# Two-part fp32r scores on two row halves of the array, with a reordered fill and key scores ahead of the weighing

**Profile.** The page is one execution under the profiler, slowest core; times in us unless marked ns, Lnnn a source line. Parts: engine busy times, 40 slices in busy tenths (PEclk is TensorE's granted clock), DMA queues, the critical chain, the costliest instruction groups (busy, mean ns, idle before and its releaser), DMA issues.

```text
span 211.2 us, 4737 instructions; the slowest of 8 cores (201.0 to 211.2 us)
## 1 busy us (share of the span) xinstructions
PE 188.5 (89%) x1624; PEld 91.3 (43%) x1625; DVE 162.2 (77%) x437; ACT 145.4 (69%) x216; POOL 133.1 (63%) x154
## 2 busy tenths in 40 slices
PE   2699538999899999998999999999999999988994
PEld 2437314333444435533544355434443343434673
DVE  7636474833389888986898789898999999989613
ACT  4977301452257888887868877888998899999610
POOL 8992210151179999796988996979766766860000
PEclk9969995555599999999999999999999999999967
DMA  5701579762000666051515250515255333000001
GB/s 149 197 0 29 104 204 273 196 193 96 0 3 9 140 216 163 18 146 37 145 33 105 81 154 25 134 56 167 36 162 165 57 143 122 3 0 3 3 0 50
DMA packets 7634, 20.15 MB, mean 95 GB/s; under 512 B 1623, under 2 KB 3291, under 8 KB 7483
## 3 DMA queue, kind: packets, MB, share of 16 engines
q1 hardware_dynamic: 7323, 19.75, 34.5%
q10 hardware_dynamic: 288, 0.10, 0.3%
HBM read 15.85 MB, written 0.46 MB: 77 GB/s over the span
## 4 chain that ended last, share of the span: by engine, by line
PE 52%; DVE 27%; issue 7%; ACT 5%; POOL 3%; DMA 3%; SPq 1%; DVEq 0%; ACTq 0%; POOLq 0%
DVE biased_s L564 14%; PE ps L923 8%; PE ps L883 8%; PE ps L851 7%; PE ps L905 6%; DVE z L582 6%; PE ps L830 4%; PE ps L832 3%; PE ps L831 3%; DMA bias<-bias_rel 3%; PE ps L799 2%; PE ps L872 2%; ACT qs L718 2%; PE ps L1049 2%; DVE ks L597 2%
## 5 line engine op out<-in xcount | busy, mean ns | idle before, releaser
L564 DVE CUSTOM_DVE_ANT_0 biased_s<-ps,bias 128x512 f32<-128x512 f32 x128 | 83.0, 686 | 25.7 <-PE ps L883 24.2
L444 POOL TENSOR_TENSOR z<-st,bias 128x512 f32<-128x512 f32 x66 | 83.8, 1281 | 24.7 <-ACT st L725 22.3
L732 ACT ACTIVATE pT<-z 128x1024 f32<-128x1024 f32 x64 | 67.6, 1063 | 0.2 <-DVE z L582 0.2
L883 PE MATMUL ps<-ks,qs 72*128 72x512 bf16 x128 | 45.4, 410 | 4.6 <-DMA qs<-parts_q 2.4
L725 ACT COPY st<-ps 128x512 f32<-128x512 f32 x66 | 37.8, 587 | 16.7 <-PE ps L905 16.1
L923 PE MATMUL ps<-pT,vu 128*9 128x128 f32 x1024 | 42.0, 274 | 0.6 <-ACT oT L712 0.6
L582 DVE TENSOR_TENSOR z<-ps,bias 128x512 f32<-128x512 f32 x62 | 41.5, 685 | 1.1 <-PE ps L905 0.8
L905 PE MATMUL ps<-qs,ks 98*128 98x512 bf16 x128 | 38.9, 384 | 1.0 <-DVE z L582 0.8
L923 PEld LDWEIGHTS ps<-pT,vu 128*9 128x9 f32 x1024 | 23.9, 90 | 17.5 <-issue 12.3
L883 PEld LDWEIGHTS ps<-ks,qs 72*128 72x128 bf16 x128 | 11.5, 102 | 36.5 <-issue 18.4
L830 PE MATMUL ps<-xh,w1h 128*128 128x512 f32 x32 | 19.2, 600 | 6.2 <-DVE gsig L547 3.8
(11 more groups left out here) (121 smaller groups left out, 179.3 us busy)
## 6 DMA issues: line engine op xcount, KB each, us to landing
bias<-bias_rel SPq DMA_DIRECT2D x16, 704.0 KB, 4.6
ks<-parts_k SPq DMA_DIRECT2D x47, 48.0 KB
w1n<-w1T SPq DMA_DIRECT2D x4, 512.0 KB, 5.3
qs<-parts_q SPq DMA_DIRECT2D x48, 24.0 KB
w2s<-w2T SPq DMA_DIRECT2D x1, 1024.0 KB, 10.7
comb_all<-x_k SPq DMA_DIRECT2D x2, 256.0 KB, 3.5
x_own<-x_q SPq DMA_DIRECT2D x1, 256.0 KB, 5.3
result_dram<-y SPq DMA_DIRECT2D x2, 128.0 KB, 1.7
```

What stands on the lines that cost most here:

```text
L444: nc.gpsimd.tensor_tensor(z[:, k % Z_BUF, n, :], st[:, at % ST_BUF, :], bias[:, (k // QT) % BIAS_BUF, off:off + Q], ALU.add).then_inc(s_ga, 1)
L564: nc.vector.tensor_tensor_reduce(biased_s[:, n, :], ps[:, n, :], bias[:, h % BIAS_BUF, off:off + 512], -1.0, HIGHEST, ALU.add, ALU.min, ne ...
L732: nc.scalar.activation(pT[:, k % PT_BUF, :, :], z[:, k % Z_BUF, :, :], ACT.Exp).then_inc(s_e, 1)
L883: nc.tensor.matmul(ps[:, n, :], qs[0:KC, h % ROWS, t * P:(t + 1) * P], ks[0:KC, h % ROWS, n * 512:(n + 1) * 512], start=True, stop=True).t ...
```

**Timings so far.**

- median of 3 runs: 212.76 us (210.75 to 213.05)
- profiled execution: 213.0 us
- its spans, core 0 to 7: 201.0, 208.6, 211.2, 206.1, 209.4, 207.0, 209.0, 207.2 us
- mean granted clock, core 0 to 7: 0.980, 0.940, 0.911, 0.932, 0.935, 0.926, 0.935, 0.958
- busy on core 2 (span 211.2 us): PE 188.5, VectorE 162.2, ScalarE 145.4, GpSimd 133.1 us
- chain that ended last: PE 52%, DVE 27%, issue 7%, ACT 5%
- mean weight load of a score tile: 102 ns (L883), 98 ns (L905)
- granted clock of core 2, 40 slices: `9969995555599999999999999999999999999967`

**Computes.**

```python
xn = _layernorm(x)
proj = xn @ w_in
k, v, q = split(proj, 3)                     # 16 heads of HD = 8
scores = einsum('bhqd,bhkd->bhqk', q, k) / sqrt(HD) + tisa_bias[h, k - q]
weights = softmax(scores)
out = einsum('bhqk,bhkd->bhqd', weights, v)
a, g = split(out @ w_gate + b_gate, 2)
attn = a * sigmoid(g)

probs = softmax(xn @ router_w.T)             # 8 experts, the top 2 kept
h = einsum('td,eid->tei', xn, w1)
y = silu(h[..., :256]) * h[..., 256:]
ffn = einsum('tei,ehi,te->th', y, w2, combine)
return x + attn + ffn
```

**Modification.**

- q and k are kept as two fp32r parts instead of three bf16 parts. The four products of parts take 32 contracted rows (34 with two rows for the maximum) instead of 72 (98).
- The rows stand twice in `qs` and `ks`, from partition 0 and from partition 64: the lower half holds keys 0 to 511, the upper half keys 512 to 1023. Tile n of a step uses half n, in `scores` and in `key_scores`; a step of key scores now covers key tiles t and t + 4. The maximum is turned and copied for both halves.
- In each step `key_scores` is issued ahead of `weigh`.
- In the fill, only one rest is made of each projection; `gate`/`up` of units 0 and 1 and VectorE's and ScalarE's work on them stand ahead of the steps (unit 1 was in step 0), the later units keep their steps, and so the last starts at step 32 instead of 35. The first head's q rows and bias are issued by SyncE, its k rows by ScalarE's queue. The idle-time matmuls read `pick` instead of a part of k. The high parts of w1 are made some steps sooner.

```diff
@@ -35,8 +35,11 @@
     BW = REL - P
     NPART = 3
     MPART = 2
-    KC = NPART * NPART * HD
-    RPART = KC // NPART
+    HP = 2
+    KC = HP * HP * HD
+    RPART = KC // HP
+    KB = KC + MPART
+    HALF = P // 2
     VC = COL_TILE
     VW = HD + 1
     ROWS = 5
...
@@ -68,12 +68,12 @@
     PATTERN_END = [(V, G_), (V, G_), (V, G_), (V, G_)]
 
 
-    FIRST = [(-1, -1, -1, 0, 0, 4, 5), (0, 0, 1, 1, 1, 4, 6)]
-    LATER = [(k, 1, 1, 1, 2, 3, 5) for k in (2, 4, 6, 8, 11, 14, 16, 19, 22, 24, 27, 30, 32, 35)]
+    FIRST = [(-1, -1, -1, -1, -1, 3, 5), (-1, -1, -1, -1, -1, 4, 5), (0, 0, 1, 1, 1, 4, 6)]
+    LATER = [(k, 1, 1, 1, 2, 3, 5) for k in (2, 4, 6, 8, 11, 14, 16, 19, 22, 24, 27, 30, 32)]
     GATE_AT, UP_AT, TANH_AT, SILU_AT, TIMES_AT, WEIGHT_AT, DOWN_AT = zip(
         *FIRST, *((k, *(k + lag for lag in lags)) for k, *lags in LATER))
-    HIGH_AT = [None, None, 4, 8, 12, 17, 22, 27]
-    SPLIT_AT = [None, None, 5, 9, 13, 18, 23, 28]
+    HIGH_AT = [None, None, 2, 5, 11, 15, 20, 25]
+    SPLIT_AT = [None, None, 3, 6, 12, 16, 21, 26]
     DRAIN_AT = STEPS
     LATE_MAX = 1
     WEIGH_SOONER = STEPS + 5
...
@@ -160,10 +160,10 @@
         xh, xl = sb("xh", [P, Q], F32R), sb("xl", [P, Q], F32R)
         vu = sb("vu", [P, KT, H, VW])
         oT = sb("oT", [P, H, P])
-        qs = sb("qs", [P, ROWS, Q], BF16)
-        ks = sb("ks", [P, ROWS, S], BF16)
-        parts_q = sb("parts_q", [P, NPART, Q], BF16)
-        parts_k = sb("parts_k", [P, NPART, S], BF16)
+        qs = sb("qs", [P, ROWS, Q], F32R)
+        ks = sb("ks", [P, ROWS, S // 2], F32R)
+        parts_q = sb("parts_q", [P, HP, Q], F32R)
+        parts_k = sb("parts_k", [P, HP, S], F32R)
         bias = sb("bias", [P, BIAS_BUF, BW])
         bias_h = sb("bias_h", [RB * HCOL, 512])
         bcols = sb("bcols", [HC, 4, NC])
...
@@ -305,15 +299,18 @@
         def part(j, n):
             return parts_q[:, n, :] if j == 0 else parts_k[:, n, (j - 1) * 512:j * 512]
 
-        def load_q_rows(eng, h):
-            for n in range(NPART):
-                eng.dma_start(qs[n * RPART:(n + 1) * RPART, h % ROWS, :],
-                              parts_q[h * HD:(h + 1) * HD, :, :]).then_inc(s_rl[h % ROWS], 16)
-
-        def load_k_rows(eng, h, n):
-            eng.dma_start(ks[n * RPART:(n + 1) * RPART, h % ROWS, :],
-                          parts_k[h * HD:(h + 1) * HD, n, :].unsqueeze(1).to_broadcast([HD, NPART, S])
-                          ).then_inc(s_rl[h % ROWS], 16)
+        def load_q_rows(eng, h, g):
+            for n in range(HP):
+                at = g * HALF + n * RPART
+                eng.dma_start(qs[at:at + RPART, h % ROWS, :].bitcast(F32),
+                              parts_q[h * HD:(h + 1) * HD, :, :].bitcast(F32)).then_inc(s_rl[h % ROWS], 16)
+
+        def load_k_rows(eng, h, g):
+            for n in range(HP):
+                at = g * HALF + n * RPART
+                src = parts_k[h * HD:(h + 1) * HD, n, g * 512:(g + 1) * 512].bitcast(F32)
+                eng.dma_start(ks[at:at + RPART, h % ROWS, :].bitcast(F32),
+                              src.unsqueeze(1).to_broadcast([HD, HP, 512])).then_inc(s_rl[h % ROWS], 16)
 
         def first_part(eng, scale, j):
             eng.wait_ge(s_pj, (1, 3, 2)[j])
...
@@ -369,29 +366,23 @@
 
                 sp.wait_ge(s_bc, 1)
                 sp.dma_start(bias_dram.rearrange("h (n c) -> n h c", c=512), bias_h[:, :]).then_inc(s_bst, 16)
-                sp.wait_ge(s_z, ROWS)
-                sp.wait_ge(s_p1[1], 1)
-                sp.wait_ge(s_p1[2], 1)
-                load_k_rows(sp, 0, 0)
-                sp.wait_ge(s_p2, 3)
-                load_k_rows(sp, 0, 1)
-                sp.wait_ge(s_zq, 1)
-                sp.wait_ge(s_p3q, 1)
-                load_q_rows(sp, 0)
+                sp.wait_ge(s_p2, 1)
+                for g in range(2):
+                    load_q_rows(sp, 0, g)
                 sp.wait_ge(s_bst, 16)
                 load_bias(0)
-                sp.wait_ge(s_p3, G)
+                sp.wait_ge(s_p2, 3)
                 load_rows(1)
+                sp.dma_start(w2s[:, :, :, :], w2T).then_inc(s_w2, 16)
                 load_bias(1)
-                sp.dma_start(w2s[:, :, :, :], w2T).then_inc(s_w2, 16)
                 load_rows(2)
+                load_w1(2)
                 load_bias(2)
                 load_rows(3)
                 load_bias(3)
                 load_rows(4)
-                load_w1(2)
                 for k in range(LAST):
-                    if k == 10:
+                    if k == 8:
                         load_w1(3)
                     if k == 13:
                         sp.dma_start(x_own[:, :, :], x_q).then_inc(s_own, 16)
...
@@ -489,8 +473,11 @@
                 nc.gpsimd.tensor_tensor(xl[:, :], xTq, xh[:, :].bitcast(F32), ALU.subtract).then_inc(s_xl, 1)
                 w1_high(pool, nc.gpsimd.tensor_copy, 0)
                 w1_rest(0)
-                pool.wait_ge(s_p2, 1)
-                nc.gpsimd.tensor_tensor(part(0, 2), resid[:, 0, :], part(0, 1), ALU.subtract).then_inc(s_p3q, 1)
+                pool.wait_ge(s_wl, 1)
+                nc.gpsimd.memset(ks[KC:KB, :, :].bitcast(F32), 1.0).then_inc(s_kp, 1)
+                pool.wait_ge(s_kp, 1)
+                nc.gpsimd.memset(ks[HALF + KC:HALF + KB, :, :].bitcast(F32), 1.0).then_inc(s_kp, 1)
+                pool.wait_ge(s_kp, 2)
                 w1_rest(1)
                 pool.wait_ge(s_dv, 18)
                 nc.gpsimd.tensor_copy(comb_parts[:, :, 0, :], comb[:, :, :]).then_inc(s_cp, 1)
...
@@ -530,15 +517,11 @@
                         nc.vector.tensor_scalar(xn[:, t, :], x_keys[:, t, :], mv[:, t, 0:1], rstd[:, t:t + 1],
                                                 ALU.subtract, ALU.mult).then_inc(s_xn, 1)
 
-                def first_rest(j, n):
+                def low_part(j):
                     dve.wait_ge(s_p1[j], 1)
-                    nc.vector.scalar_tensor_tensor(out=resid[:, j, :], in0=ps[:, B_P[j], :],
-                                                   scalar=SCALE if j == 0 else 1.0, in1=part(j, 0), op0=ALU.mult,
-                                                   op1=ALU.subtract).then_inc(s_r1, 1)
-
-                def last_part(j, n):
-                    dve.wait_ge(s_p2, n + 1)
-                    nc.vector.tensor_tensor(part(j, 2), resid[:, j, :], part(j, 1), ALU.subtract).then_inc(s_p3, 1)
+                    nc.vector.scalar_tensor_tensor(out=part(j, 1), in0=ps[:, B_P[j], :],
+                                                   scalar=SCALE if j == 0 else 1.0, in1=part(j, 0).bitcast(F32),
+                                                   op0=ALU.mult, op1=ALU.subtract).then_inc(s_p2, 1)
 
                 def gate_sigmoid(u):
                     dve.wait_ge(s_th, u + 1)
...
@@ -592,20 +575,17 @@
                                             o[:, :, :, 0:HD], rsum[:, hs, :].unsqueeze(3).to_broadcast([P, HG, QT, HD]),
                                             ALU.mult).then_inc(s_an, 1)
 
-                dve.wait_ge(s_kp, 2)
-                for i in range(ROWS):
-                    nc.vector.tensor_copy(ks[PAD:P, i, :].bitcast(F32),
-                                          key_pad[PAD:P, :].bitcast(F32).to_broadcast([P - PAD, S // 2])).then_inc(s_z, 1)
+                nc.vector.memset(comb_rows[:, :], 0.0).then_inc(s_cz, 1)
                 dve.wait_ge(s_bp, 16)
                 nc.vector.scalar_tensor_tensor(out=nsharp[:, :], in0=bcols[:, 1, :], scalar=-1.0, in1=bcols[:, 1, :],
                                                op0=ALU.mult, op1=ALU.min).then_inc(s_bd, 1)
                 statistics(0, 1)
-                statistics(1, 0)
-                normalise_tokens(0, 1)
                 dve.wait_ge(s_mk, 16)
                 nc.vector.tensor_tensor(amp_h[:, :, :], mask[:, :, :],
                                         bcols[:, 0, :].unsqueeze(2).to_broadcast([HC, NC, HCOL]),
                                         ALU.mult).then_inc(s_bd, 1)
+                statistics(1, 0)
+                normalise_tokens(0, 1)
                 normalise_tokens(1, 0)
                 dve.wait_ge(s_xt, 1)
                 nc.vector.tensor_copy(xTq, ps[:, 1, ::-1]).then_inc(s_xc, 1)
...
@@ -613,11 +593,11 @@
                 dve.wait_ge(s_xt, 2)
                 nc.vector.tensor_copy(xT[:, 0, :], ps[:, 0, :]).then_inc(s_xc, 1)
 
-                first_rest(0, 0)
-                first_rest(2, 1)
-                first_rest(1, 2)
-                last_part(2, 1)
-                last_part(1, 2)
+                low_part(0)
+                low_part(2)
+                low_part(1)
+                gate_sigmoid(0)
+                times_up(0)
 
                 logits = ps[:, B_R, 0:QT * E].rearrange("p (t e) -> p t e", e=E)
                 lg, pr, eq, sel1, rest, eq2, sel2 = (small[:, n] for n in range(7))
...
@@ -642,6 +622,8 @@
                 step(nc.vector.tensor_reduce(sm, pr, AX.X, ALU.add))
                 step(nc.vector.reciprocal(rs, sm))
```

(116 more changed lines are left out.)

5 lines of the change are left out of this document (removed).

**Forecast.** Limits in turn: the fill, a TensorE-bound stretch mostly begun at half clock, VectorE from about 140 us. 212.8 - 5 (fill) - 2.5 (half clock) - 3 (full clock) gave about 202.5 us, 8 times in 10 between 195 and 209.

**Outcome.** The kernel now needs 32.3% more time.

The changed kernel took 281.2 us (278.61 to 282.62) beside 212.77 us before: 1.323 times as long, 95% interval 1.310 to 1.336. Forecast were 202.5 us.

What follows compares the result with a forecast made beforehand.

Steps and rivals of the forecast that it cites:

- a fill that keeps the clock up or loses it longer: Fill: keeping the clock up could give 195 us, losing it longer 209; core 0, hardly slowed, had 201.0 us.
- a shorter way to GpSimd's input: Full-clock steps with expert units: key scores ahead of the weighing shorten this way, counted within that stretch's 3 us.
- Pairs that overlap were to free 0.2 us each at full clock: Full-clock stretch with expert units: overlapping score tiles free 0.2 us a pair; 3 us counted, as VectorE and GpSimd are busy.
- The expected 0.4 us a step at full clock: Full-clock stretch with expert units: overlap of pairs frees 0.4 us a step; only 3 us counted over 80.
- there the overlap pays: Half-clock stretch before key scores: pairs of 0.88 us overlap, seven steps at 0.4 us and some after, 2 to 3 us.
- From 140 us on nothing changes, as VectorE's work is the same.: Last stretch, taken as bound by VectorE from about 140 us: no gain or loss counted.
- The fill: Start of the span: unit 1 moved into idle time gives some 4 us, earlier bias and fewer split passes 1; sum 5.
- The format: Score matmuls at full clock: bf16 pair 0.43 us, one fp32r matmul 0.23, so fp32r alone costs almost nothing.
- The risk that was named: TensorE-bound steps: no overlap, fp32r weight loads exposed, 14 us less 5 from the fill, 222 us; slower overall 0.09.

**Why the prediction was wrong.**

**The main cause.** Two parts of the change together kept TensorE at half clock for most of the second half of the span: the score matmuls contract 32 and 34 rows instead of 72 and 98, and key scores stand ahead of the weighing. With these two alone put into the kernel before, which kept its bf16 scores and its old fill (the few rows leave out the products with the second and third part of k), it took 274.8 us (a second run 284.4), 1.31 times the 209.6 us of the kernel before beside it; the changed kernel took 281.2 us, 1.32 times. With both undone in the changed kernel (64 rows by adding zeros, old order) it took 221.3 us.

| kernel | many rows, old order | many rows, new order | few rows, old order | few rows, new order |
|---|---|---|---|---|
| bf16, old fill (72 and 98, or 32 and 34 rows) | 209.5 us | 220.6 us | 244.0 us | 274.8 us |
| fp32r, pairs, new fill (64, or 32 and 34 rows) | 221.3 us | 242.1 us | 237.4 us | 281.2 us |

The kernel before took 209.5 to 209.6 us beside the others of this table and 212.8 beside the changed kernel, so differences to the 281.2 us carry some 3 us.

**The clock was taken for a matter of the fill.** The prediction widened its range, to 195 and 209 us, for a fill that keeps the clock up or loses it longer, and let the rest run at full clock as before, where the records show 1.00 from 58 us to the drain. That step failed by far the most. In the changed kernel the granted clock is full in the stretch from 42 to 58 us, 0.70 on average between 60 and 140 us, and 0.50 from 160 to 260 us: 1.2 instead of 2.4 GHz. It doesn't come back there although TensorE is busy for 38.20 of 40 us between 160 and 200. With the old order alone it is even busy for 50.00 of 50 us at 0.50. The kernel before had come back from half clock at 58 us, and it kept full clock from its last expert matmul (143.5 us) to 200 us. With few rows and nothing else changed in that kernel the clock was 1.00 from 105 to 152.7 us, where the last expert matmul had started at 145.6, and 0.50 from there to 231 us. It reads as if the expert matmuls, over 128 rows and 128 columns, held the clock up, and the few-row scores with the weighing (128 rows, 9 columns) did not. No run tests that by itself. With 64 rows for each tile, half of them zeros, and the old order, the clock is 1.00 between 60 and 140 us and 0.90 between 140 and 190, where few rows give 0.98 and 0.50. The Trainium skill, "TensorE: Matmul & The Clock Gate", Part 1, says that the gate is set by how busy the PE has been recently. Here the busy share of the page is no measure of that, as the 50.00 of 50 us at half clock show; where they differ, the measurement decides.

**The order was booked as a small gain.** The prediction counted key scores ahead of the weighing as a shorter way to GpSimd's input. In the kernel before it cost 11.0 us by itself, at an unchanged clock. TensorE runs its list in order, so what waits longest holds up all behind it: key scores wait for ScalarE to copy the turned maximum and for a bank to be read. The weighing waited for neither and filled that time. ScalarE runs in order too, and ahead of the maximum it copies a head's output, which waits for the weighing: with the weighing behind key scores that copy comes later as well. VectorE's wait for scores rose from 24.2 to 35.7 us over the span. In the changed kernel the maximum is copied twice, one behind the other, and TensorE's waits for these copies come to 14.9 us, one of them 1.16 us at 121 us; with the old order they come to 5.3. And a clock that few rows hardly hold up falls sooner with such gaps: in the changed kernel the old order alone took the clock between 60 and 140 us from 0.70 to 0.98 and the time from 281.2 to 237.4 us. Of these 43.8 us the shorter waits explain 9.6. Steps 44 to 60, at half clock with either order, took 49.05 us in the new and 42.50 in the old; in the steps before them the clock differs as well. That the gaps work through the clock beyond the time that they last is read from this; which gaps, and how long they have to be, was not measured.

**Pairs that overlap were to free 0.2 us each at full clock.** They do run side by side: a pair covers 0.49 us, and a single tile is recorded with at least 467 ns. But the next matmul of another kind starts 0.42 to 0.43 us after the pair, and a pair one after the other had taken 0.43. The expected 0.4 us a step at full clock is 0. Each pair stands between matmuls that use all 128 rows or another part of the array, and the time won in it goes where the array changes from one to the other. The Trainium skill, "TensorEngine Tiling (Array Packing)", section Key Properties, says that changing the tiling mode drains the TensorE; the trace agrees: with 64 rows in both kinds, scores start 0.34 us after a pair of key scores, where the weighing starts 0.43 us after one; and with the new order scores, key scores and weighing start within 0.67 us with 64 rows and 0.85 with 32 and 34. In bf16 the few rows show the same from the other side: at full clock a pair of key scores started 0.53 us (median of the recorded starts) before scores, with 98 and 72 rows 0.44. At half clock the pair takes 0.72 instead of 0.88 us; there the overlap pays, and far less than the clock costs.

**"From 140 us on nothing changes, as VectorE's work is the same."** VectorE's work was the same (160.3 for 162.2 us in all). But TensorE at half clock became the limit: a step of scores, key scores and weighing alone is 0.72 + 0.73 + 0.97 = 2.42 us there, before anything else, and VectorE, which had been busy for 48.06 us between 140 and 190 us, was busy for 28.39. TensorE had been close behind VectorE in that stretch, busy for 47.19 of 50 us, and had no room for half a clock.

**What was right.** The fill, nearly: the second step's maximum came 4.17 us sooner, where 5 were counted, 3.20 for moving unit 1 ahead of the steps (4 counted) and 0.97 for the earlier bias and fewer passes (1 counted). The format: the pairs with fp32r take no longer than those in bf16. The risk that was named, wider weight loads in the open without overlap, at 222 us, was the wrong mechanism: the pairs overlap, and the loss is reproduced in bf16 with weight loads of 98 ns.

**Left open.** With both causes undone the changed kernel is still 11.7 us over the kernel before. Part of it belongs to the experiment: writing the zeros delays the first maximum to 34.4 us, where the changed kernel with the old order has 29.6. The clock of 0.90 between 140 and 190 us, the second copy of the maximum and more DMA issues may share the rest; it was not divided. Nor was it separated whether the number of contracted rows counts as such, or the number of rows times the time that they stream; both fell together. A rival stands beside it: between scores with 32 rows and key scores with 34 the array seems to change its tiling, as a pair takes 0.43 us there and 0.34 with 64 and 64 rows, and in bf16 0.53 us and 0.44 with 72 and 98. So every kernel with few rows here also changes tiling more often, and no run has few rows without these changes; whether the clock follows the rows or the changes is not shown. Each of the two bf16 kernels with few rows has two runs, 3 and 10 us apart; the 19.7 us that rows and order cost together beyond their sum stand on these.

**What to carry to other kernels.**

Ahead of a change that makes matmuls smaller in rows, ask what the granted clock will do, and not only how long each matmul takes: fewer rows saved nothing at full clock here and cost 34.5 us through the clock and the changes of tiling, and zeros in the empty rows gave 39 us back. Look at the stretches by themselves: with the old order the clock fell for good only after the last matmul over 128 rows and 128 columns. On an engine that runs in order, put what waits for another engine behind work that is ready, and ask what that other engine waits for in turn; the swap of two lines cost 11.0 us by itself and 43.8 us where the clock was already weak. Test the parts of a change alone and together, as 34.5 and 11.0 us became 65.2.

**What the runs showed of the hardware.**

- A stretch in which TensorE was busy for 50.00 of 50 us stayed at a granted clock of 0.50, with 32 and 34 rows in the score matmuls, where 64 rows, half of them zeros, had 0.90 and 72 and 98 rows 1.00. The busy share doesn't tell what the clock goes by.
- With 32 and 34 rows in bf16 and the old order the clock was 1.00 from 105 to 152.7 us and 0.50 from there to 231 us; the last expert matmul (128 rows, 128 columns) had started at 145.6 us. With 72 and 98 rows it was 1.00 for the 56.5 us after the last one started.
- Tiles on two row halves run side by side (0.49 us for both, at least 467 ns for one), yet the pair takes 0.42 to 0.43 us until a matmul of another tiling, and 0.34 us until one of the same (key scores to scores, 64 rows in both).
- 512 columns of fp32r and of bf16 take about the same, 0.23 and 0.22 us at full clock.
